# Time mix of two recurrent layers: where TensorE sums the states, and the order around the group norm's variance

## The diff under test

In each slot of TensorE's list the sum of states (in even slots) now stands behind the replication and ahead of the slot's products, where before it stood behind both. In tile 2 the product w is issued after two mix products instead of before them; the variance product keeps its place at the front. In tile 3 the product r goes ahead of the variance product on TensorE, ScalarE evicts them in that order, and VectorE's `gscale` moves from slot 5 to slot 6, ahead of `gated`. No operation is added or left out.

```diff
--- before
+++ after
@@ PE_AT, tiles 2 and 3
         [["v", "mixw0", "mixv0"], ["k", "mixw1", "mixv1"], ["gmean", "mixw2", "mixv2"], ["r", "mixw3", "mixv3"],
-         ["gvar", "w", "mixk0", "mixr0"], ["bonus", "mixk1", "mixr1"], ["g", "mixk2", "mixr2"],
+         ["gvar", "mixk0", "mixr0", "w"], ["bonus", "mixk1", "mixr1"], ["g", "mixk2", "mixr2"],
          ["mixk3", "mixr3", "dec"]],
-        [["v", "out0"], ["out1", "out2"], ["k", "gmean"], ["out3", "w"], ["gvar", "r"], ["g"], ["bonus", "mixg0"],
+        [["v", "out0"], ["out1", "out2"], ["k", "gmean"], ["out3", "w"], ["r", "gvar"], ["g"], ["bonus", "mixg0"],
          ["mixg1", "mixg2"]]]
@@ DVE_AT, tile 3
-        [["mixk3", "mixr3"], ["att", "out0"], ["out1", "out2"], ["gmean"], ["out3"], ["gscale"], ["gated"],
+        [["mixk3", "mixr3"], ["att", "out0"], ["out1", "out2"], ["gmean"], ["out3"], [], ["gscale", "gated"],
          ["bonus", "mixg0"]]]
@@ ACT_AT, tile 3
-        ["v", "k", "gmean", "w", "gvar", "r", "g"]]
+        ["v", "k", "gmean", "w", "r", "gvar", "g"]]
@@ TensorE, one slot
                         replicate(*after(b, ft), p + 2 - PAIRS)
-                    for name in PE_AT[ft][p]:
-                        if kept(name, ft, part):
-                            extra(name, *target(name, b, ft))
                     if p in (2, 4, 6):
                         reduce(b, ft, (p - 2) // 2)
                     if p == 0 and not (part == "first" and ft == 0):
                         reduce(*before(b, ft), 3)
+                    for name in PE_AT[ft][p]:
+                        if kept(name, ft, part):
+                            extra(name, *target(name, b, ft))
```

## The program it belongs to

```python
xa = _ln(x, ln1_w, ln1_b)
sx = token_shift(xa)                                   # previous token minus this one
xxx = tanh((xa + sx * maa_x) @ maa_w1)                 # "lora"
xm = xa + sx * (maa_stack + xxx @ maa_w2)              # five mixes: k, w, v, r, g
w = exp(-exp(time_decay + tanh(xw @ td_w1) @ td_w2))
r, k, v, g = xr @ Wr.T, xk @ Wk.T, xv @ Wv.T, silu(xg @ Wg.T)

def step(s, rkvw):                                     # heads of 16 channels, s is 16 x 16 per head
    a = k_t[..., :, None] * v_t[..., None, :]
    out = einsum('bhi,bhij->bhj', r_t, u * a + s)
    return a + w_t[..., :, None] * s, out
out = scan(step, s0, (r, k, v, w))
og = (out - mean(out)) / sqrt(var(out) + eps)          # per head
x1 = x + (og * gn_w + gn_b) * g @ Wo.T
```

## Where the time went without the edit

| | |
|---|---|
| time, median of 3 runs | 4692.05 us (4690.46 to 4697.64) |
| time of the profiled execution, its span | 4687.77 us, 4686.1 us |
| mean granted TensorE clock | 0.917 of full speed |
| TensorE matmul busy | 3937.3 us, 84% |
| VectorE busy | 3118.0 us, 67% |
| GpSimd busy | 1729.4 us, 37% |
| ScalarE busy | 1501.4 us, 32% |
| scans of L1 and L3, 128 each | 2281 ns each |
| sums of states, first to last | 1492.9 to 2183.6 us (L1), 3745.7 to 4434.4 us (L3) |

### Profiler output for the unedited kernel

The page is one execution under the profiler, slowest core; times in us unless marked ns, Lnnn a source line. Parts: engine busy times, 40 slices in busy tenths (PEclk is TensorE's granted clock), DMA queues, the critical chain, the costliest instruction groups (busy, mean ns, idle before and its releaser), DMA issues. The chain is left out here.

```text
span 4686.1 us, 50715 instructions
## 1 busy us (share of the span) xinstructions
PE 3937.3 (84%) x16610; PEld 1763.5 (38%) x16610; DVE 3118.0 (67%) x3761; ACT 1501.4 (32%) x1721; POOL 1729.4 (37%) x927
## 2 busy tenths in 40 slices
PE   6989989869997888886765998898988788888668
PEld 2333333347762233332552333343333223233246
DVE  4767666542325888985664867677775488898754
ACT  1333232322111232222321545445454122232232
POOL 1655555720004656663540000000000356666454
PEclk7999999989998999998886999999999789999889
DMA  3111111110010000001024141322310200000000
GB/s 132 52 35 53 35 55 38 29 73 1 0 57 23 24 16 24 16 24 54 18 97 86 42 89 19 86 52 52 75 24 1 75 20 24 16 24 19 13 37 27
DMA packets 74024, 191.64 MB, mean 41 GB/s; under 512 B 12016, under 2 KB 34288, under 8 KB 67760
## 3 DMA queue, kind: packets, MB, share of 16 engines
q1 hardware_dynamic: 69744, 163.34, 12.4%
q0 software_dynamic: 4032, 25.17, 1.6%
HBM read 144.82 MB, written 42.99 MB: 40 GB/s over the span
## 5 line engine op out<-in xcount | busy, mean ns | idle before, releaser
L2418 DVE TENSOR_REDUCE gq_mx<-gq_dve_bank 128x1 f32<-128x512 f32 x1024 | 659.0, 686 | 133.3 <-PE gq_dve_bank L2198 98.9
L2593 ACT ACTIVATE gq_probs<-gq_score 128x1024 f32<-128x1024 f32 x512 | 506.6, 1023 | 500.8 <-PE gq_score L2216 498.4
L1592 POOL TENSOR_TENSOR at_total<-at_total,at_probs 128x1024 f32<-128x1024 f32 x192 | 449.5, 2376 | 68.0 <-ACT at_probs L1552 68.0
L1552 ACT ACTIVATE at_probs<-at_score 128x1024 f32<-128x1024 f32 x256 | 250.8, 1021 | 589.5 <-PE at_score L1264 537.5
L737 POOL TENSOR_TENSOR L1tm_states<-L1tm_states,L1tm_r 128x1024 f32<-128x1024 f32 x128 | 301.4, 2354 | 249.6 <-DVE L1tm_states L480 249.4
L737 POOL TENSOR_TENSOR L3tm_states<-L3tm_states,L3tm_r 128x1024 f32<-128x1024 f32 x128 | 301.3, 2354 | 249.5 <-DVE L3tm_states L480 249.3
L2198 PE MATMUL gq_dve_bank<-gq_k_st,gq_q_st 48*128 48x512 f32 x1024 | 256.8, 498 | 126.3 <-DVE gq_mx L2418 98.3
L1433 DVE TENSOR_REDUCE at_mx<-at_dve_bank 128x1 f32<-128x512 f32 x512 | 316.6, 684 | 46.1 <-PE at_dve_bank L1247 44.0
L2102 POOL CAST gq_q_hi<-gq_qf 128x512 fp32r<-128x512 f32 x16 | 9.7, 609 | 814.1 <-DVEq L2405 814.1
L480 DVE TENSOR_TENSOR_SCAN L1tm_states<-L1tm_w,L1tm_kv_bank 128x1024 f32<-128x1024 f32 x128 | 292.0, 2281 | 24.7 <-PE L1tm_out_bank L338 16.7
L480 DVE TENSOR_TENSOR_SCAN L3tm_states<-L3tm_w,L3tm_kv_bank 128x1024 f32<-128x1024 f32 x128 | 292.0, 2281 | 23.4 <-PE L3tm_out_bank L338 15.4
(11 more groups left out here) (405 smaller groups left out, 7732.3 us busy)
## 6 DMA issues: line engine op xcount, KB each, us to landing
at_k_st<-k_parts SPq DMA_DIRECT2D x48, 256.0 KB, 4.4
gq_q_st<-q_parts SPq DMA_DIRECT2D x96, 128.0 KB, 4.4
at_ctxT<-context SPq DMA_DIRECT2D x4, 2048.0 KB, 7.1
k_parts<-at_k_part SPq DMA_DIRECT2D x16, 512.0 KB, 2.6
L1tm_v_st<-v_parts SPq DMA_DIRECT2D x16, 512.0 KB, 3.5
L1cm_mask_b<-L_mask SPq DMA_DIRECT2D x4, 2048.0 KB, 7.1
gq_ctxT<-context POOLq DMA_DIRECT2D x4, 2048.0 KB, 9.5
gq_mask<-L_mask POOLq DMA_DIRECT2D x16, 512.0 KB, 5.3
```

The costliest lines, as they stand in the source:

```text
L1552: nc.scalar.activation(probs[i % 4][:], score[unit][:], ACT.Exp, scale=SCALE).then_inc(score_free, 1)
L1592: nc.gpsimd.tensor_tensor(heads, probs[unit][:] if kt == 1 else heads, probs[i % 4][:], ALU.add)\
L2418: nc.vector.tensor_reduce(mx[:, h, qt, half:half + 1], full(base)[:], AX_X, ALU.max).then_inc(dve_free, 1)
L2593: nc.scalar.activation(probs[i % 4][:], score[unit][:], ACT.Exp).then_inc(score_free, 1)
```

## Expected

VectorE's scans and TensorE's products were taken to hold each other up in the time mixes. Gains of 6.2 us for each of 8 batches, about 50 us, less 5 us, gave 4647 us, 8 times in 10 between 4612 and 4686.

## On the chip

The kernel needs nearly the same time, 0.18% less.

The changed kernel takes 4684.57 us against 4691.86 us (medians of 20 runs each); the ratio is 0.9982, 95% interval 0.9976 to 0.9988. It is faster by 7.3 us between the medians (0.18% by the ratio), where 45 us were forecast.

What follows compares the result with a forecast made beforehand.

Steps and rivals of the forecast that it cites:

- That the waits for the sums would vanish: Both layers' time mixes: sums ahead of products find their states nearly always ready; VectorE had waited 84.2 us for them.
- That not all of this would come back: Attention add of tile 3: TensorE hardly paused there, so VectorE, let go earlier, only meets the next replication; no size.
- The gain in tile 3 from a scan that no longer stands 3.69 us for a sum behind the product r: Fourth slot of tile 3: the scan does not wait and the next replication comes about 3.7 us earlier.
- The gain of 1 us a batch in tile 2: Tile 2: the decay product's wait for ScalarE no longer holds up two mixes, about 1 us a batch.
- The 1.5 us a batch for the other sums: Remaining sums of the time mixes: an allowance of 1.5 us gained in each of 8 batches.
- The 5 us taken off for products that start 1.07 us later: Products standing behind the sums: they start 1.07 us later, 5 us subtracted from the gain.
- the way to the other side: Tile 2: three sums ahead of mixes cost 26 us in 8 batches; with nothing gained 4718 us; slower given 0.08.

## Review

### Why the prediction was only partly right

4647 us were forecast, a gain of 45 us; 4684.57 us were measured, ratio 0.9982, a gain of 7.3 us between the medians. A gain of more than 0.2% had been given 0.84; 0.18% came. The main cause of the small gain: the sums that stand in tile 2 now precede the mixes that VectorE needs first there, and this takes back most of what tile 3 wins. In the profiled executions the eight tiles 3 fell from 345.7 to 317.0 us, and the eight tiles 2 rose from 368.3 to 388.1 us. With those four sums alone put back behind the products the kernel took 4654.53 us, 38 us under the kernel before, ratio 0.9925 in place of 0.9982, and the tiles 2 took 367.6 us. With those four sums alone in front, and nothing else changed, the kernel before became slower by 0.45%, to 4712.09 us; there the tiles 2 grew by 8.5 us and the tiles 3 by 5.9 us, so what the sums cost, and where, depends on the rest.

- **That the waits for the sums would vanish** was right: 84.2 us of VectorE's waits for them became 10.0 us.
- **That not all of this would come back** was right. Around the attention add of tile 3 VectorE was to meet the next replication instead; it met the first output product ahead of that: its wait of 3.45 us for the sum became one of 4.38 us for this product, as these two rows show, before and after:

```profile
1808.69 0.69 DVE L491 TENSOR_TENSOR L1tm_att<-L1tm_out_bank,L1tm_bonus 128x512 f32<-128x512 f32 x1 [3.45 <-PE L1tm_out_bank L338]
```

```profile
1815.97 0.69 DVE L514 TENSOR_TENSOR activations<-activations,L1tm_dve_bank 128x512 f32 x1 [4.38 <-PE L1tm_dve_bank L369]
```

- **The gain in tile 3 from a scan that no longer stands 3.69 us for a sum behind the product r**, counted at 3.7 us in each of 8 batches or 29.6 us, had the right way, and the tiles 3 gained 28.7 us. That the sum fits so closely is in part luck. In either layer the first three batches gained 3.2 to 5.2 us each and the last, which has no product for r there, 0.9 or 1.6 us; and the six products for r ran at a granted clock of 0.60 to 0.70 before and of 1.00 after, which took 11.4 us off them together and stood in no term. The gain took both parts of the change: all sums in front with the old lists gained 16.3 us in tile 3, the reordered lists with the sums behind 13.9 us.
- **The gain of 1 us a batch in tile 2**, 8 us, from the decay product going behind two mixes, was wrong: with the three reordered lists alone and the sums left behind the products, tile 2 was 0.8 us shorter over 8 batches, as its slot 5 lost 3.0 us and its slot 7 gained 3.3 us. The row of waits behind this term was misread as well: three of its six waits, 3.1 of the 6.9 us, stand in tile 1.
- **The 1.5 us a batch for the other sums**, 12 us, was too much: tile 0 gained 4.1 us and tile 1 0.2 us. Even the 4.1 us are not shown to come from the sums: with the change made in tile 3 alone, tile 0 became 5.5 us shorter with its own sums where they were.
- **The 5 us taken off for products that start 1.07 us later** is the step that failed most: this term was some 15 us too small, as tile 2 alone lost 19.8 us. The forecast named this loss, at 26 us, as the way to the other side, and then left it out of its sum as if it excluded the gain. Both happened: -28.7 - 4.1 - 0.2 + 19.8 = -13.2 us in the profiled executions, and -7.3 us between the medians. The two terms before this one, at 8 and 12 us, were together another 15 us too large.

What would have shown it from the profile of before is the order in which VectorE takes TensorE's results. In tile 2 the list has the two mixes ahead of the attention add, and in the batch shown the first mix already waited 1.39 us for TensorE; a sum of 1.07 us ahead of it could only lengthen that wait (it became 3.62 us), and released nothing that VectorE could take sooner. In tile 3's slot 5 the scan came next and had waited 3.69 us for the sum itself.

What stays open: tiles also change length with nothing reordered in them. With the change in tile 3 alone, tile 2 grew by 7.2 us and tile 1 by 4.9 us, and tile 0 fell by 5.5 us. For one slot of tile 2 the cause is given below; for the rest it is open. TensorE's clock also has a share that no run separates: with the change, the product for r in tile 2 took 5.29 or 6.09 us in six of eight batches (granted clock 0.68 where it took 5.29 us), where it had taken 3.60 us in all eight and did so again with tile 2's sums put back. Why the clock fell at one place and not at another is not shown: in the kernel before, the same product also took 3.60 us where TensorE had stood 2.30 us ahead of it.

### What to carry to other kernels

When an in-order engine feeds another, put its work in the order in which the consumer takes the results, slot by slot, and not all work of one kind first: with every sum put first and every list left as it was, tile 3 shortened by 2.0 us a batch and tile 2 lengthened by 3.0 us. Judge it by the row that shows what the consumer takes next and how long it already waits for it; a wait that is removed counts only if the next thing on the consumer's list is ready. And when a loss can stand beside a gain, subtract it from the sum, rather than keep it for the unlucky case.

### What the runs showed of the hardware that was not expected

The scaling of the group norm (L503, one instruction of VectorE on 128x512 elements) took from 0.75 to 2.91 us, and the long ones ran beside work of GpSimd. With the change in tile 3 alone, one started while an add of GpSimd still ran (up to 1779.45 us), went on beside the next one, and ended 0.55 us after that (1779.39 + 2.90 = 1782.29 us, and 1779.41 + 2.33 = 1781.74 us):

```profile
1779.39 2.90 DVE L503 SCALAR_TENSOR_TENSOR L1tm_att<-L1tm_att,L1tm_vec,L1tm_gstd 128x512 f32<-128x512 f32 x1 [0.15 <-DVE L1tm_bonus L494]
```

```profile
1779.41 2.33 POOL L715 TENSOR_TENSOR L1tm_streamv<-L1tm_streamv,L1tm_xa 128x1024 f32<-128x1024 f32 x1
```

In the kernel before, one that started with GpSimd idle took 0.75 us:

```profile
1828.47 0.75 DVE L503 SCALAR_TENSOR_TENSOR L1tm_att<-L1tm_att,L1tm_vec,L1tm_gstd 128x512 f32<-128x512 f32 x1 [1.90 <-ACT L1tm_gstd L621]
```

This explains part of the time given back in the run with tile 3 alone: in that slot of tile 2 the scaling took 2.90 us in place of 1.41 us, and the wait ahead of it, for a bonus product that took 1.84 us in place of 1.13 us, was 1.36 us in place of 0.56 us; the slot was 9.8 us in place of 7.5 us. The same slot of the other layer grew alike, with a scaling of 2.91 us; together this is 4.6 of the 7.2 us that tile 2 grew there. The Trainium skill says in "SBUF — State Buffer", section "SBUF: two separate sides", that VectorE and GpSimd share a pair of ports as an exclusive lock that a VectorE instruction with two inputs in SBUF also needs beside a GpSimd instruction that reads SBUF, and that the loser blocks for the whole instruction of the other. The two rows agree: this instruction reads att and gstd from SBUF, and beside an add of 2.33 us it took 2.15 us longer than alone.
